# An expert-routed feed-forward kernel: a shorter opening and another order of the steps within a tile

## The chip, the cores and the metric

The kernel runs on one core of a Trainium2 chip. Time is device microseconds of one execution, lower is better. The core has TensorE (matrix products into the accumulation memory PSUM), VectorE, ScalarE and GpSimd, each with its own queue of instructions, and SyncE, which here only issues DMAs. The engines wait for one another by semaphores.

## The reference, cut to what matters

```python
# cond layer: one 256x256 matrix per batch b, mixed from 8 matrices
w_bot = einsum('bg,got->bot', y, weight * mask)
xc = einsum('bnt,bot->bno', x, w_bot) + bias          # x: (2, 1024, 256)
# feed-forward, 8 experts, the best of the gate takes each token
top1 = argmax(xc @ gate_w.T + gate_b)
y_e = relu(xc @ w1[e].T + b1[e]) @ w2[e].T + b2[e]    # 256 -> 1024 -> 256
out = x + (y_e of the token's expert)
```

2048 tokens, 8 experts, all float32 at the interface.

## The kernel before

**Opening.** TensorE computes the cond matrices, the gate's logits and the rows xc of all 16 token tiles; VectorE finds the expert of each token and builds tables: `tok_of_slot` (which token sits in which slot; slots are grouped by expert and padded to tiles of 128) and `tile_plan` (for each slot tile its expert, and how many weight chunks are to be split by then). Semaphore `routed` says that tok_of_slot is there, `experts_known` that the plans are. ScalarE copies the rows out of PSUM (`rows_ready`), and SyncE stores them to DRAM in five stores (`rows_stored[0..4]`, in `both_rows`, beside the input x). SyncE also loads the expert weights in 32 chunks of 512 KB (`load_chunk(e, q)`, four for each expert: two of w1, two of w2). Chunks 0 to 3 are loaded early, chunks 4 to 7 between the row stores, the others from the time when the first gather is in, three in flight. `confirm` waits for a chunk and raises `landed`. TensorE also spreads b2 over the partitions in the opening (line 864), and ScalarE scales it into `b2_all` (line 491).

**Split chunks.** Every float32 product is done with three float16 products: x = high + low, w = high + low, and high·high + high·low + low·high. ScalarE makes the high half of a chunk (`high_late`, line 487), VectorE then makes the low half (`low_late`, line 606). Chunks 4 to 31 are split in the tile loop, as the plan says (usually two per tile; `split_chunks`).

**Tile loop.** 21 slot tiles are used in this run (up to 23 are possible; of the last ones each step stands in a branch). For tile i, with b = i % 2:

- GpSimd gathers the tile's rows by `tok_of_slot` into one of six places of `rows_in` (line 402, `x_in`), and scatters the results to `out` (line 407). Gather i+5 is issued behind scatter i, and waits for the scatter that used its place before.
- TensorE: `turn_x(i)` transposes the rows into PSUM (line 886), `layer1(i)` does 48 matmuls into the two PSUM banks of `ps_h[b]` (line 898), `layer2(i)` 24 matmuls into `ps_y[b]` (line 914).
- ScalarE: `seed_h(i)` writes b1 into the banks of `ps_h[b]` (line 507) and first waits until VectorE's `h_lo` of tile i-2 has read them; `x_hi(i)` makes the high half of x (line 499); `h_hi(i)` applies relu, in two halves (line 521); `seed_y(i)` writes b2 into `ps_y[b]` (line 514).
- VectorE: `w1_copy(i)` puts the expert's w1 into place (line 688; left out where it is there already), `x_lo(i)` (line 706) and `h_lo(i)`, in two halves (line 714), make the low halves, `y_out(i)` adds layer 2 to the input rows (line 719), which lets the scatter go.

The order within the iteration of tile i is written out by hand for each engine:

```python
# TensorE:  turn_x(i+1), layer1(i), layer2(i-1)
# ScalarE:  x_hi(i+1), splits, plan, seed_h(i+1), h_hi(i) (2 halves), seed_y(i)
# VectorE:  w1_copy(i+1), x_lo(i+1), y_out(i-2), splits, plan, h_lo(i) (2 halves)
```

Layer 1 of tile i waits for w1_copy(i), x_lo(i) and seed_h(i); layer 2 for the halves of h_lo and for seed_y. Each engine keeps its order whatever the others do.

Of the kernel before, what the change touches and what calls it, by code (L numbers as in the profile page):

```python
# [28 lines left out]
ALU = mybir.AluOpType  # L29
ACT = mybir.ActivationFunctionType  # L30
# [6 lines left out]
P = 128  # L37
B, S, D = 2, 1024, 256
# [28 lines left out]
IN_FLIGHT = 3  # L67
WARM = 8
EP = 32
# [5 lines left out]
def build(nc, x_t, x_rows, cond_y, cond_w, cond_mask, cond_bias, gate_t, gate_b, w_all, b1, b2, out):  # L75
    both_rows = nc.dram_tensor("both_rows", [TOK, 2 * D], F32, kind="Internal").ap()
    with ExitStack() as ctx:
        def sb(name, shape, dt=F32):
            return ctx.enter_context(nc.sbuf_tensor(name, shape, dt))

        def sem(name):
            return ctx.enter_context(nc.semaphore(name))
# [52 lines left out]
        b2_all = sb("b2_all", [P, E, D])  # L135
        b2_rows = sb("b2_rows", [E, D])
        y_all = sb("y_all", [P, B * G])
# [53 lines left out]
        ps_wbot1 = psum[:, 4, :]  # L191
        ps_b2 = [psum[:, 1 + n, :] for n in range(E // 2)]
        ps_count, ps_tok = psum[:, 0, E * TT:2 * E * TT], psum[:, 0, 2 * E * TT:2 * E * TT + ST]
# [22 lines left out]
        y_seeded = sem("y_seeded")  # L216
        b2_ps = sem("b2_ps")
        b2_ready = sem("b2_ready")
        h_seeded = sem("h_seeded")
# [94 lines left out]
        def _(sp):  # L314
# [25 lines left out]
            for q in range(CPE):  # L340
                load_chunk(0, q)
            for q in range(CPE):
                confirm(q, 1)
            for n in range(len(STORES)):
                store_rows(n)
                if n < CPE - 1:
                    load_chunk(1, n)
            load_chunk(1, CPE - 1)
            for q in range(CPE):
                confirm(q, LOADED // CPE)  # L350

            sp.wait_ge(x_in[0], 16)
            sp.wait_ge(wbot0_ready, 1)
            sp.wait_ge(wbot1_ready, 1)
            sp.wait_ge(rows_ps, TT)
            for n in range(len(STORES)):
                sp.wait_ge(rows_stored[n], 16)
            for q in range(IN_FLIGHT):
# [68 lines left out]
        def _(act):  # L427
# [5 lines left out]
            act.dma_start(gate_bias[:, :], gate_b).then_inc(ld_small, 16)  # L433
            act.dma_start(b2_rows[:, :], b2).then_inc(ld_b2, 16)
            act.wait_ge(consts, 1)
# [52 lines left out]

            for n in range(E // 2):
                act.wait_ge(b2_ps, n + 1)  # L490
                a.mul(b2_all[:, 2 * n:2 * n + 2, :].rearrange("p a n -> p (a n)"), ps_b2[n], WSCALE * WSCALE).then_inc(b2_ready, 1)
            act.wait_ge(experts_known, 1)
# [17 lines left out]
            def seed_y(i, b, e):  # L510

                if late(i, 2):
                    act.wait_ge(y_ready, i - 1)
                a.copy(ps_y[b], b2_all[:, bass.ds(e, 1), :].rearrange("p a n -> p (a n)")).then_inc(y_seeded, 1)  # L514

            def h_hi(i, b):
                if late(i, 2):
                    act.wait_ge(y_ps, i - 1)
                for q in range(2):
                    act.wait_ge(h_ps, 2 * i + q + 1)  # L520
                    a.activation(hT[:, b, 0, q * HALF:(q + 1) * HALF], ps_h[b][q], ACT.Relu).then_inc(hhi_ready, 1)  # L521

# [3 lines left out]
            act.wait_ge(primed, 1)  # L526
            act.wait_ge(b2_ready, E // 2)
            seed_h(0, 0, plan.next_expert)
# [4 lines left out]
            def tile(i, b, r, turn, plan):  # L533
                if_used(act, used, i + 1, lambda: x_hi(i + 1, 1 - b))
                if_used(act, used, i + 2, lambda: split_chunks(act, high_late, plan.goal, plan.next_goal))
                next_plan = following_plan(act, i, plan)
                if_used(act, used, i + 1, lambda: seed_h(i + 1, 1 - b, plan.next_expert))
                if_used(act, used, i, lambda: h_hi(i, b))
                if_used(act, used, i, lambda: seed_y(i, b, plan.expert))
                return next_plan  # L540
# [4 lines left out]
        def _(dve):  # L545
# [164 lines left out]

            def h_lo(i, b):
                for q in range(2):
                    dve.wait_ge(hhi_ready, 2 * i + q + 1)
                    v.scalar_tensor_tensor(hT[:, b, 1, q * HALF:(q + 1) * HALF], ps_h[b][q], 0.0,  # L714
                                           hT[:, b, 0, q * HALF:(q + 1) * HALF], ALU.max, ALU.subtract).then_inc(hlo_ready, 1)

# [15 lines left out]
            with dve.Else():  # L732
                dve.nop()
            low(2)
            low(3)
            x_lo(0, 0)
            for n in range(FIRST_STORES, len(STORES)):
# [8 lines left out]
            def tile(i, b, r, turn, plan):  # L746
                if_used(dve, used, i + 1, lambda: w1_copy(i + 1, 1 - b, plan))
                if_used(dve, used, i + 1, lambda: x_lo(i + 1, 1 - b))
                if late(i, 2):
                    if_used(dve, used, i - 2, lambda: y_out(i - 2, b, (r - 2) % RING))  # L750
                if_used(dve, used, i + 2, lambda: split_chunks(dve, low_late, plan.goal, plan.next_goal))
                next_plan = following_plan(dve, i, plan)
                if_used(dve, used, i, lambda: h_lo(i, b))
                return next_plan
# [6 lines left out]
        def _(pe):  # L761
# [95 lines left out]
            for t in range(TT):  # L857
                pe.wait_ge(tok_rhs_ready, t + 2)
                last = t_.matmul(ps_tok, oh_slot[:, t, :], tok_rhs[:, t, :], start=(t == 0), stop=(t == TT - 1))
            last.then_inc(tok_ps, 1)  # L860
            pe.wait_ge(rows_ready, TT)
            pe.wait_ge(ld_b2, 16)
            for e in range(E):
                last = t_.matmul(ps_b2[e // 2][:, e % 2 * D:(e % 2 + 1) * D], ident[0:E, e:e + 1].to_broadcast([E, P]), b2_rows[:, :],
                                 start=(e % 2 == 0), stop=(e % 2 == 1), skip_group_check=True)
                if e % 2 == 1:
                    last.then_inc(b2_ps, 1)
            for bank in (5, 6):
# [101 lines left out]
```

## Time and profile before

| | |
|---|---|
| median of 3 runs | 185.2 us (183.8 to 189.07) |
| the profiled execution | 183.17 us |
| its span, first to last instruction | 181.4 us |
| busy share: TensorE matmul / weight load | 89% / 75% |
| VectorE, ScalarE, GpSimd | 67%, 60%, 33% |

A busy share is an average over a stage that prepares (up to about 45 us), a stage in which chunks are split, and a stage in which they are not, and says little about what comes last in any of them.

### The profile page before, as it was taken

How to read it: one execution, taken by the hardware profiler on the slowest of the kernel's cores; microseconds unless marked ns; L12 is line 12 of the kernel's file. 1: busy time of each engine (PE TensorE's matmuls, PEld its weight loads, DVE VectorE, ACT ScalarE, POOL GpSimd, SP SyncE). 2: the span in 40 equal slices, each digit the busy share in tenths (PEclk: the TensorE clock that was granted, in tenths of full speed). 3: DMA queues.
4: the chain of work that ended last, by engine and by line, in shares of the span. 5: the costliest groups of instructions: out<-in, count | busy, mean ns of one | idle time of the engine just before them, and what ended most of it. 6: DMA issues, size and time to landing. Idle time of an engine off the chain costs nothing.

```text
span 181.4 us, 6237 instructions
## 1 busy us (share of the span) xinstructions
PE 161.4 (89%) x1790; PEld 136.2 (75%) x1791; DVE 121.3 (67%) x226; ACT 109.6 (60%) x197; POOL 59.8 (33%) x59
## 2 busy tenths in 40 slices
PE   5799899998689999997996999999999999999720
PEld 2247688733589999895974999999998999888610
DVE  0495999858678979899999427879774334543100
ACT  2607987241898899699975439988765543553000
POOL 8200000038600333264097526444535323222220
PEclk9999999958999999999999699999999999999997
DMA  3999999937997888789952220122212212010000
GB/s 80 359 409 408 400 374 302 401 151 175 355 345 251 302 274 260 256 245 347 300 219 71 60 60 18 37 58 87 54 57 72 75 51 61 29 34 31 4 34 0
DMA packets 13657, 32.22 MB, mean 178 GB/s; under 512 B 2611, under 2 KB 6843, under 8 KB 13632
## 3 DMA queue, kind: packets, MB, share of 16 engines
q1 hardware_dynamic: 8144, 23.34, 37.0%
q0 software_dynamic: 2688, 6.30, 11.2%
q10 hardware_dynamic: 2800, 2.27, 3.7%
q8 instruction: 13, 0.21, 0.4%
q14 instruction: 12, 0.10, 0.2%
HBM read 29.02 MB, written 6.95 MB: 198 GB/s over the span
## 4 chain that ended last, share of the span: by engine, by line
PE 42%; DMA 9%; issue 4%; POOL 3%; ACT 3%; ACTq 2%; DVE 1%; DVEq 0%; POOLq 0%
PE psum L914 21%; PE psum L898 20%; DMA rows_in<-both_rows,tok_of_slot 6%; DMA out<-rows_in,tok_of_slot 4%; POOL out L407 3%; PE psum L886 2%; ACT hT L521 1%; ACT wsp L487 1%; DVE rows_in L719 1%; ACT psum L507 1%; ACTq L487 1%; DVE hT L714 0%; ACTq L280 0%; ACTq L269 0%; ACTq L279 0%
## 5 line engine op out<-in xcount | busy, mean ns | idle before, releaser
L898 PE MATMUL psum<-xs,stage 128*128 128x128 f16 x1008 | 61.5, 222 | 1.2 <-issue 0.8
L898 PEld LDWEIGHTS psum<-xs,stage 128*128 128x128 f16 x1008 | 59.3, 99 | 2.6 <-issue 2.2
L914 PE MATMUL psum<-wsp,hT 128*128 x504 | 58.6, 273 | 1.6 <-issue 1.1
L914 PEld LDWEIGHTS psum<-wsp,hT 128*128 128x128 f16 x504 | 47.5, 98 | 8.7 <-issue 2.8
L407 POOL DMA_INDIRECT out<-rows_in,tok_of_slot x21 | 27.4, 1303 | 73.3 <-DVE rows_in L719 69.1
L402 POOL DMA_INDIRECT rows_in<-both_rows,tok_of_slot x21 | 27.9, 1329 | 41.8 <-issue 39.1
L714 DVE SCALAR_TENSOR_TENSOR hT<-psum,hT 128x512 f16<-128x512 f32 x42 | 27.1, 684 | 14.6 <-ACT hT L521 14.4
L606 DVE SCALAR_TENSOR_TENSOR wsp<-wsp x28 | 32.8, 1218 | 5.4 <-ACT wsp L487 5.0
L487 ACT ACTIVATE wsp<-wsp x28 | 27.8, 1048 | 3.9 <-issue 2.6
L507 ACT ACTIVATE psum<-b_col 128x1024 f32 x21 | 21.3, 1016 | 10.5 <-issue 8.6
L521 ACT ACTIVATE hT<-psum 128x512 f16<-128x512 f32 x42 | 22.6, 583 | 6.3 <-PE psum L898 6.2
L499 ACT ACTIVATE xs<-psum,bias_col 128x128 f16<-128x128 f32 x42 | 13.2, 365 | 19.6 <-PE psum L886 18.9
L706 DVE SCALAR_TENSOR_TENSOR xs<-psum,bias_col,xs 128x128 f16<-128x128 f32 x42 | 12.7, 344 | 10.8 <-ACT xs L499 9.2
L688 DVE COPY stage<-wsp 128x4096 f16 (+1 forms) x11 | 13.4, 1220 | 3.3 <-issue 2.0
L886 PE MATMUL psum<-ident,rows_in 128*128 128x128 f32 x42 | 8.3, 280 | 5.5 <-DMA rows_in<-both_rows,tok_of_slot 5.5
L719 DVE SCALAR_TENSOR_TENSOR rows_in<-psum,rows_in 128x256 f32<-128x256 f32 x21 | 8.7, 414 | 6.3 <-PE psum L914 6.3
L793 PE MATMUL psum<-stage,wsp 128*128 128x256 f16 x96 | 10.8, 273 | 0.7 <-issue 0.7
L793 PEld LDWEIGHTS psum<-stage,wsp 128*128 128x128 f16 x96 | 9.3, 98 | 1.9 <-issue 0.9
L886 PEld LDWEIGHTS psum<-ident,rows_in 128*128 128x128 f32 x42 | 5.0, 140 | 7.3 <-DMA rows_in<-both_rows,tok_of_slot 6.8
L820 PE MATMUL psum<-ones_h 128*128 128x512 bf16 x24 | 8.7, 537 | 1.9 <-POOL ones L377 1.9
L829 PE MATMUL psum<-wsp,hT 128*128 128x512 f32 x16 | 7.3, 602 | 1.1 <-ACT hT L439 1.1
L514 ACT COPY psum<-b_all 128x256 f32 x21 | 8.0, 383 | 0.3 <-DVE rows_in L719 0.3
(104 smaller groups left out, 90.9 us busy)
## 6 DMA issues: line engine op xcount, KB each, us to landing
wsp<-w_all SPq DMA_DIRECT2D x32, 512.0 KB
wsp<-cond_w SPq DMA_DIRECT2D x4, 512.0 KB, 6.8
wsp<-x_t SPq DMA_DIRECT2D x2, 1024.0 KB, 10.8
both_rows<-x_rows ACTq DMA_DIRECT2D x2, 1024.0 KB, 11.8
both_rows<-stage SPq DMA_DIRECT2D x1, 768.0 KB, 5.3
both_rows<-stage SPq DMA_DIRECT2D x1, 512.0 KB, 5.9
both_rows<-stage SPq DMA_DIRECT2D x1, 384.0 KB, 6.0
rows_in<-both_rows,tok_of_slot POOLq DMA_INDIRECT x21, 5.3
```

The source lines that it names most:

```text
L402: g.indirect_dma_start(rows_in[:, i % RING, :], None, both_rows, token(i), bounds_check=TOK - 1, oob_is_err=False).then_inc(x_in[i % RING] ...
L407: g.indirect_dma_start(out, token(i), res[:, i % RING, :], None, bounds_check=TOK - 1, oob_is_err=False).then_inc(stored[i % RING], 16)
L487: a.mul(hi_of(m + EARLY), place32(m + EARLY + AHEAD), WSCALE).then_inc(hi_ready, 1)
L507: a.mul(psum[:, 1 + 2 * b:3 + 2 * b, :].rearrange("p q (c n) -> p (q c) n", n=P), b1_col[:, bass.ds(e * KH, KH)].unsqueeze(2).to_broadcast ...
L521: a.activation(hT[:, b, 0, q * HALF:(q + 1) * HALF], ps_h[b][q], ACT.Relu).then_inc(hhi_ready, 1)
L606: v.scalar_tensor_tensor(lo_of(m + EARLY), place32(m + EARLY + AHEAD), WSCALE, hi_of(m + EARLY), ALU.mult, ALU.subtract).then_inc(lo_late, 1)
L688: v.tensor_copy(w1s[:, b, :], wsp[:, bass.ds(expert * (CPE * 2 * CH), CPL * 2 * CH)]).then_inc(w1_ready, 1)
L714: v.scalar_tensor_tensor(hT[:, b, 1, q * HALF:(q + 1) * HALF], ps_h[b][q], 0.0, hT[:, b, 0, q * HALF:(q + 1) * HALF], ALU.max, ALU.subtrac ...
L793: last = t_.matmul(ps_rows[t % 4], x16[:, xp, k, t * P:(t + 1) * P], w_t[:, b, wp, k * D:(k + 1) * D], start=(k + xp + wp == 0), stop=(k = ...
L886: last = t_.transpose(ps_xT[b][:, k * P:(k + 1) * P], xg[:, r, k * P:(k + 1) * P], ident[:, :])
L898: last = t_.matmul(o, w1s[:, b, w:w + P], xs[:, b, xp, k * P:(k + 1) * P], start=False, stop=(c % 4 == 3 and k == KD - 1 and wp == 1), ski ...
L914: last = t_.matmul(ps_y[b], hT[:, b, hp, c * P:(c + 1) * P], w, start=False, stop=(c == KH - 1 and w is low), skip_group_check=True)
```

## The change

Opening: b2 is loaded by one DMA that repeats it over the 128 partitions, on SyncE's queue behind chunks 0 to 3; TensorE's b2 matmuls and ScalarE's four copies go, and `seed_y` multiplies by the scale instead of copying. Chunks 4 to 7 are loaded behind the last row store: two as soon as all stores have landed, one after gather 0 and one after gather 1; chunk 8 and later ones after gather 2. TensorE gets more matmuls whose result isn't used (`WARM` 10 for 8, one between each two of the 16 token matmuls, six for two before `primed`, 24 and 4 for 16 before the loop), and no longer waits for the stores. VectorE does x_lo(0) in front of the low halves of chunks 2 and 3.

Tile loop, the new orders within the iteration of tile i:

```
TensorE:  layer1(i), turn_x(i+1), layer2(i-1)
ScalarE:  seed_h(i+1), splits, plan, h_hi(i) first half, x_hi(i+1), h_hi(i) second half, seed_y(i)
VectorE:  y_out(i-2), w1_copy(i+1), splits, plan, h_lo(i) first half, x_lo(i+1), h_lo(i) second half
```

```diff
-WARM = 8
+WARM = 10
@@ SyncE
             for q in range(CPE):
                 load_chunk(0, q)
+            sp.dma_start(b2_all[:, :, :], b2.partition_broadcast(P)).then_inc(ld_b2, 16)
             for q in range(CPE):
                 confirm(q, 1)
             for n in range(len(STORES)):
                 store_rows(n)
-                if n < CPE - 1:
-                    load_chunk(1, n)
-            load_chunk(1, CPE - 1)
-            for q in range(CPE):
-                confirm(q, LOADED // CPE)
-
-            sp.wait_ge(x_in[0], 16)
-            sp.wait_ge(wbot0_ready, 1)
-            sp.wait_ge(wbot1_ready, 1)
             sp.wait_ge(rows_ps, TT)
             for n in range(len(STORES)):
                 sp.wait_ge(rows_stored[n], 16)
+            load_chunk(1, 0)
+            load_chunk(1, 1)
+            sp.wait_ge(x_in[0], 16)
+            load_chunk(1, 2)
+            sp.wait_ge(x_in[1], 16)
+            load_chunk(1, 3)
+            for q in range(CPE):
+                confirm(q, LOADED // CPE)
+            sp.wait_ge(x_in[2], 16)
+            sp.wait_ge(wbot0_ready, 1)
+            sp.wait_ge(wbot1_ready, 1)
@@ ScalarE
-            act.dma_start(b2_rows[:, :], b2).then_inc(ld_b2, 16)
...
-            for n in range(E // 2):
-                act.wait_ge(b2_ps, n + 1)
-                a.mul(b2_all[:, 2 * n:2 * n + 2, :].rearrange("p a n -> p (a n)"), ps_b2[n], WSCALE * WSCALE).then_inc(b2_ready, 1)
...
-                if_used(act, used, i + 1, lambda: x_hi(i + 1, 1 - b))
+                if_used(act, used, i + 1, lambda: seed_h(i + 1, 1 - b, plan.next_expert))
                 if_used(act, used, i + 2, lambda: split_chunks(act, high_late, plan.goal, plan.next_goal))
                 next_plan = following_plan(act, i, plan)
-                if_used(act, used, i + 1, lambda: seed_h(i + 1, 1 - b, plan.next_expert))
-                if_used(act, used, i, lambda: h_hi(i, b))
+                if_used(act, used, i, lambda: h_hi(i, b, 0))
+                if_used(act, used, i + 1, lambda: x_hi(i + 1, 1 - b))
+                if_used(act, used, i, lambda: h_hi(i, b, 1))
                 if_used(act, used, i, lambda: seed_y(i, b, plan.expert))
@@ VectorE
+            x_lo(0, 0)
             low(2)
             low(3)
-            x_lo(0, 0)
...
-                if_used(dve, used, i + 1, lambda: w1_copy(i + 1, 1 - b, plan))
-                if_used(dve, used, i + 1, lambda: x_lo(i + 1, 1 - b))
                 if late(i, 2):
                     if_used(dve, used, i - 2, lambda: y_out(i - 2, b, (r - 2) % RING))
+                if_used(dve, used, i + 1, lambda: w1_copy(i + 1, 1 - b, plan))
                 if_used(dve, used, i + 2, lambda: split_chunks(dve, low_late, plan.goal, plan.next_goal))
                 next_plan = following_plan(dve, i, plan)
-                if_used(dve, used, i, lambda: h_lo(i, b))
+                if_used(dve, used, i, lambda: h_lo(i, b, 0))
+                if_used(dve, used, i + 1, lambda: x_lo(i + 1, 1 - b))
+                if_used(dve, used, i, lambda: h_lo(i, b, 1))
@@ TensorE
-            pe.wait_ge(ld_b2, 16)
-            for e in range(E):
-                last = t_.matmul(ps_b2[e // 2][:, e % 2 * D:(e % 2 + 1) * D], ident[0:E, e:e + 1].to_broadcast([E, P]), b2_rows[:, :],
...
-            for bank in (5, 6):
+            for bank in range(1, 7):
...
-            pe.wait_ge(routed, 1)
-            for n in range(len(STORES)):
-                pe.wait_ge(rows_stored[n], 16)
-            keep_clock_up(16)
+            keep_clock_up(24)
             pe.wait_ge(experts_known, 1)
...
+            pe.wait_ge(routed, 1)
             turn_x(0, 0, 0, 1)
+            keep_clock_up(4)
 
             def tile(i, b, r, turn, plan=None):
+                if_used(pe, used, i, lambda: layer1(i, b))
                 if_used(pe, used, i + 1, lambda: turn_x(i + 1, 1 - b, (r + 1) % RING, turn + (1 if r == RING - 1 else 0)))
-                if_used(pe, used, i, lambda: layer1(i, b))
                 if late(i, 1):
                     if_used(pe, used, i - 1, lambda: layer2(i - 1, 1 - b))
```

## Rows read from the trace of the kernel before

**Rows 1.** The page's part 4, the chain that ended last, shares by line

```profile
PE psum L914 21%; PE psum L898 20%; DMA rows_in<-both_rows,tok_of_slot 6%; DMA out<-rows_in,tok_of_slot 4%; POOL out L407 3%; PE psum L886 2%; ACT hT L521 1%; ACT wsp L487 1%; DVE rows_in L719 1%; ACT psum L507 1%; ACTq L487 1%; DVE hT L714 0%; ACTq L280 0%; ACTq L269 0%; ACTq L279 0%
```

**Rows 2.** Timeline of TensorE: start us, duration us, line, operation, [idle before <-releaser]

```profile
107.39 2.84 PE L898 MATMUL psum<-xs,stage 128*128 128x128 f16 x48
...
112.91 2.84 PE L898 MATMUL psum<-xs,stage 128*128 128x128 f16 x48
...
129.49 2.84 PE L898 MATMUL psum<-xs,stage 128*128 128x128 f16 x48
```

**Rows 3.** The same timeline, turns that waited, starts of layer 1

```profile
50.62 0.44 PE L886 MATMUL psum<-ident,rows_in 128*128 128x128 f32 x2 [1.87 <-DMA rows_in<-both_rows,tok_of_slot]
50.89 2.84 PE L898 MATMUL psum<-xs,stage 128*128 128x128 f16 x48
...
85.96 0.44 PE L886 MATMUL psum<-ident,rows_in 128*128 128x128 f32 x2 [1.27 <-DMA rows_in<-both_rows,tok_of_slot]
...
99.98 0.44 PE L886 MATMUL psum<-ident,rows_in 128*128 128x128 f32 x2 [1.98 <-DMA rows_in<-both_rows,tok_of_slot]
100.25 4.47 PE L898 MATMUL psum<-xs,stage 128*128 128x128 f16 x48
```

**Rows 4.** Timeline of VectorE, one tile with two splits, and a later h_lo

```profile
68.34 1.22 DVE L688 COPY stage<-wsp 128x4096 f16 x1
69.47 0.60 DVE L706 SCALAR_TENSOR_TENSOR xs<-psum,bias_col,xs 128x128 f16<-128x128 f32 x2
70.00 0.41 DVE L719 SCALAR_TENSOR_TENSOR rows_in<-psum,rows_in 128x256 f32<-128x256 f32 x1
...
72.77 1.29 DVE L714 SCALAR_TENSOR_TENSOR hT<-psum,hT 128x512 f16<-128x512 f32 x2
...
94.37 1.28 DVE L714 SCALAR_TENSOR_TENSOR hT<-psum,hT 128x512 f16<-128x512 f32 x2
```

**Rows 5.** Timeline of ScalarE: a seed_h that waited, a later pair of splits

```profile
95.92 1.03 ACT L507 ACTIVATE psum<-b_col 128x1024 f32 x1 [1.81 <-DVE hT L714]
...
108.62 2.00 ACT L487 ACTIVATE wsp<-wsp  x2 [0.31 <-issue]
110.53 1.00 ACT L507 ACTIVATE psum<-b_col 128x1024 f32 x1
```

**Rows 6.** Timeline of VectorE, the low halves of that pair

```profile
110.15 2.36 DVE L606 SCALAR_TENSOR_TENSOR wsp<-wsp  x2 [0.87 <-ACT wsp L487]
```

**Rows 7.** Timeline of TensorE in the opening

```profile
33.05 4.89 PE L864 MATMUL psum<-b_rows,ident 8*128 8x256 f32 x16
...
45.70 3.04 PE L898 MATMUL psum<-xs,stage 128*128 128x128 f16 x48 [0.78 <-issue]
```

**Rows 8.** Timeline of VectorE from low(0) to the w1 copy of tile 1

```profile
37.99 2.36 DVE L600 SCALAR_TENSOR_TENSOR wsp<-wsp 128x1024 f16<-128x1024 f32 x2 [1.85 <-issue]
40.65 1.23 DVE L688 COPY stage<-wsp 128x4096 f16<-128x4096 f16 x1 [0.30 <-DVE wsp L600]
...
44.99 0.61 DVE L706 SCALAR_TENSOR_TENSOR xs<-psum,bias_col,xs 128x128 f16<-128x128 f32 x2 [0.85 <-ACT xs L499]
47.25 1.23 DVE L688 COPY stage<-wsp 128x4096 f16 x1 [1.65 <-issue]
```

**Rows 9.** Gather 0, the last row store; issue-to-landing times of both_rows, of rows_in

```profile
39.05 1.22 POOL L402 DMA_INDIRECT rows_in<-both_rows,tok_of_slot  x1 [33.61 <-issue]
...
31.95 0.55 SPq L337 DMA_DIRECT2D both_rows<-stage  x1
...
DMA to landing us min/median/max: 3.4/6.0/13.5
...
DMA to landing us min/median/max: 3.4/5.3/7.9
```

**Rows 10.** Windows: length, busy us by engine, granted TensorE clock, DMA share, GB/s

```profile
32.00:36.00 4.00, 4.00 (x19) 3.10 (x20) 3.41 (x22) 1.19 (x2) 0.00 (x0) 0.93 1.05 402
...
38.00:39.00 1.00, 1.00 (x3) 0.30 (x2) 1.00 (x1) 0.57 (x1) 0.00 (x0) 0.50 0.16 66
...
101.00:102.00 1.00, 1.00 (x12) 1.00 (x10) 0.80 (x3) 0.26 (x2) 0.52 (x1) 0.50 0.00 0
```

More of the change, by code:

```diff
@@ L135, in build @@
         b2_all = sb("b2_all", [P, E, D])
-        b2_rows = sb("b2_rows", [E, D])
         y_all = sb("y_all", [P, B * G])
@@ L191, in build @@
         ps_wbot1 = psum[:, 4, :]
-        ps_b2 = [psum[:, 1 + n, :] for n in range(E // 2)]
         ps_count, ps_tok = psum[:, 0, E * TT:2 * E * TT], psum[:, 0, 2 * E * TT:2 * E * TT + ST]
@@ L216, in build @@
         y_seeded = sem("y_seeded")
-        b2_ps = sem("b2_ps")
-        b2_ready = sem("b2_ready")
         h_seeded = sem("h_seeded")
@@ L513, in seed_y, with h_hi @@
                     act.wait_ge(y_ready, i - 1)
-                a.copy(ps_y[b], b2_all[:, bass.ds(e, 1), :].rearrange("p a n -> p (a n)")).then_inc(y_seeded, 1)
-            def h_hi(i, b):
-                if late(i, 2):
+                if not late(i, 1):
+                    act.wait_ge(ld_b2, 16)
+                a.mul(ps_y[b], b2_all[:, bass.ds(e, 1), :].rearrange("p a n -> p (a n)"),
+                      WSCALE * WSCALE).then_inc(y_seeded, 1)
+            def h_hi(i, b, q):
+                if q == 0 and late(i, 2):
                     act.wait_ge(y_ps, i - 1)
-                for q in range(2):
-                    act.wait_ge(h_ps, 2 * i + q + 1)
-                    a.activation(hT[:, b, 0, q * HALF:(q + 1) * HALF], ps_h[b][q], ACT.Relu).then_inc(hhi_ready, 1)
+                act.wait_ge(h_ps, 2 * i + q + 1)
+                a.activation(hT[:, b, 0, q * HALF:(q + 1) * HALF], ps_h[b][q], ACT.Relu).then_inc(hhi_ready, 1)
             used = load_used(act)
@@ L526, in _ @@
             act.wait_ge(primed, 1)
-            act.wait_ge(b2_ready, E // 2)
             seed_h(0, 0, plan.next_expert)
@@ L709, in x_lo, with h_lo @@
                 last.then_inc(xlo_ready, 1)
[L711 to L715, printed above, removed]
+            def h_lo(i, b, q):
+                dve.wait_ge(hhi_ready, 2 * i + q + 1)
+                v.scalar_tensor_tensor(hT[:, b, 1, q * HALF:(q + 1) * HALF], ps_h[b][q], 0.0,
+                                       hT[:, b, 0, q * HALF:(q + 1) * HALF], ALU.max, ALU.subtract).then_inc(hlo_ready, 1)
             def y_out(i, b, r):
@@ L859, in _ @@
                 last = t_.matmul(ps_tok, oh_slot[:, t, :], tok_rhs[:, t, :], start=(t == 0), stop=(t == TT - 1))
-            last.then_inc(tok_ps, 1)
-            pe.wait_ge(rows_ready, TT)
-            pe.wait_ge(ld_b2, 16)
-            for e in range(E):
-                last = t_.matmul(ps_b2[e // 2][:, e % 2 * D:(e % 2 + 1) * D], ident[0:E, e:e + 1].to_broadcast([E, P]), b2_rows[:, :],
-                                 start=(e % 2 == 0), stop=(e % 2 == 1), skip_group_check=True)
-                if e % 2 == 1:
-                    last.then_inc(b2_ps, 1)
-            for bank in (5, 6):
+                if t == TT - 1:
+                    last.then_inc(tok_ps, 1)
+                else:
+                    t_.matmul(psum[:, 3, 0:D], ones_h[:, :], ones_h[:, :].unsqueeze(1).to_broadcast([P, 2, P]),
+                              start=True, stop=True)
+            pe.wait_ge(rows_ready, TT)
+            for bank in range(1, 7):
                 last = t_.matmul(psum[:, bank, :], ones_h[:, :], ones_h[:, :].unsqueeze(1).to_broadcast([P, 4, P]),
```

## The prediction

> **What bounds the kernel now.** I read the chain that ended last first: the longest pieces are TensorE's, layer 2 with 21% and layer 1 with 20% of the span, and DMA of gathered rows follows with 6% [rows 1]. Next came TensorE's timeline. Tile 10 starts layer 1 at 107.39 and tile 11 at 112.91, so one tile takes 5.52 us, and that is TensorE's own work with no gap: turn, layer 1, layer 2 [rows 2]. From layer 1 of tile 0 (45.70) [rows 7] to layer 1 of tile 14 (129.49) [rows 2] are 83.8 us. Fourteen such tiles less the layer 2 that tile 0 lacks (about 2.6) would be 74.7, so some 9 us are stalls, nearly all before tile 10. The places stand in [rows 3]: TensorE waits 1.87, 1.27 and 1.98 us for a gather in front of a turn, and after the last one layer 1 takes 4.47 us where it usually takes 2.84. The last two tiles before it split four chunks each, which adds the rest.
>
> Then VectorE and ScalarE, because the change reorders them. In a tile that copies w1 and splits two chunks, VectorE runs without a gap from 68.34 to the next copy at 73.97 (72.77 plus two halves of 0.60): 5.6 us [rows 4]. So through the tiles that split chunks VectorE is as full as TensorE. It keeps up only because everything that it waits for is ready: ScalarE makes the high halves of the chunks at the beginning of the tile, right behind x_hi, while VectorE is at the copy, x_lo and y_out, and the seed of h comes behind them (108.62 two splits, 110.53 the seed) [rows 5]. 28 chunks are split in this stage: two in each of tiles 0 to 5, four in tiles 6 and 7, none in 8 and 9, two in 10 to 13.
>
> **The opening, part by part.** Last gone is TensorE's b2 work: 16 matmuls, 4.89 us [rows 7], then ScalarE's four copies. None of it is last now: layer 1 of tile 0 at 45.70 follows x_lo(0), 44.99 to 45.60 [rows 7, 8], which follows gather 0, issued at 39.05 [rows 9]. GpSimd starts it when the last row store has landed. Now those stores are queued between chunk loads; the last is issued at 31.95, and with the median of 6.0 us to landing [rows 9] it lands at 37.95, 1.1 before the gather starts. After the change only b2 is ahead of them (1 MB, at the 402 GB/s that the queues moved from 32 to 36 us [rows 10] 2.6 us of DMA time, spent before the stores are due), and the 2 MB of chunks 4 to 7 are behind. Those 2 MB were 5.2 us at that rate, of which 3.1 can be had: the last store can be issued 0.5 earlier, at 31.4, as the chunk load in front of it goes, and lands 3.4 us later, the shortest landing of these queues [rows 9]. Gather 0 then goes 1.1 behind that, at 35.9, lands the median 5.3 us later [rows 9] at 41.2, and turn, x_hi and x_lo follow (0.4 + 0.65 + 0.65). VectorE's own path allows no more: low(0) cannot start before the tables are made, 37.99, low(0), low(1) and the w1 copy end at 41.88 [rows 8], x_lo 0.6 later, at 42.5. I add 0.3 for the 15 extra warm matmuls that stand between the token matmuls (bounds 0 and 1). So layer 1 of tile 0 starts at about 43.1 in place of 45.7, a gain of 2.6. Bounds: 3.0 gained where the gather is early, nothing where it takes 7.9 us, because chunks 4 and 5 are now issued in the same moment as gather 0.
>
> WARM 10 costs two matmuls of 512 columns (under 0.5 us each, four times the columns of a layer-1 matmul, 2.68 / 48 = 0.056, at half clock) while the first cond matmul waits for its weights: nothing. The longer warming (24 and 4 in place of 16) lies in the wait for gather 0. At full clock 24 times 0.22 from about 35 end at 40.2; at the half clock at which this stretch ran before (granted 0.50 at 38 us [rows 10]) they would end at 45 and eat the gain. I take full clock, as the b2 matmuls, in which the clock fell, are gone, and the denser matmuls before them ran at 1.00. The b2 seed with a factor is still one ScalarE operation of 0.38 us: nothing. Chunk 8 is now requested after gather 2 (some 44 to 47 us in place of 42.6) and needed past 58: nothing.
>
> In tile 0 low(2) and low(3) move behind x_lo(0). VectorE then has 2.3 (those two), 1.14 (w1 copy), 2.3 (two splits), 0.6 (h_lo, first half), 0.53 (x_lo(1)), and tile 1 can start 7.0 us after tile 0, at 50.1; before it was 50.89 [rows 3]. The idle 1.65 us in front of the first copy [rows 8] I take as hidden behind the two lows.
>
> **The tile loop.** TensorE's turn behind layer 1 gives a gather 2.9 us more before it is missed, and y_out as VectorE's first step starts the scatter, and so the next gather, some 1.5 to 5 us earlier. The later gather waits (1.27 + 1.98 = 3.3) and the slow layer 1 behind them (1.6) go [rows 3]. What is late next is the point of the whole sum.
>
> ScalarE's order is now seed_h(i+1), splits, first half of h_hi(i), x_hi(i+1), second half, seed_y. seed_h(i+1) waits for the last h_lo of tile i-1, since it writes the same PSUM banks. VectorE's order is y_out, w1 copy, splits, h_lo first half, x_lo(i+1), h_lo second half. So the last h_lo of one tile releases seed_h, seed_h stands in front of the high halves, these release VectorE's low halves, and those stand in front of the next h_lo and of x_lo, for which layer 1 of the next tile waits. That is a closed loop through two engines, once per tile:
> - last h_lo ends to seed_h starts: 94.37 + 1.28 = 95.65 [rows 4] to 95.92 [rows 5], 0.27
> - seed_h: 1.01 with 0.05 overlapped by the next, 0.95 [rows 5]
> - first high half: 1.05 (two are 2.00 with the same overlap) [rows 5]
> - its end (108.62 + 1.05 = 109.67) to VectorE's low half (110.15), 0.48 [rows 5, 6]
> - two low halves, 2.36 [rows 6]
> - h_lo first half 0.60, x_lo 0.53 (69.47 to 70.00), h_lo second half 0.69 (two are 1.29) [rows 4]
>
> Together 6.93 us, against 5.52 of TensorE: 1.4 us lost in each such tile. y_out and the w1 copy (0.33 + 1.14) fit under seed_h and the high half (2.75), so the copy no longer matters. Before, the seed sat behind the splits, and the loop from h_lo over seed_h and h_hi back to h_lo was about 3.1 us. With four chunks the low halves take 2.26 more (ScalarE's, at 0.95 each, stay ahead of VectorE's 1.13): 9.2 us. A tile that splits nothing is TensorE's again: turn ends 3.05 after the start, x_hi 3.7, x_lo 4.4, under 5.52.
>
> The sum: tile 0 at 43.1, tile 1 at 50.1. Tiles 1 to 5, five times 6.93, 34.6: tile 6 at 84.7. Tiles 6 and 7, 18.4: 103.1. Tiles 8 and 9 at 5.52: 114.1. Tile 10 follows a tile in which VectorE had been early, 5.8; tiles 11 to 13, 20.8: tile 14 at 140.7. Before it was 129.49 [rows 2]. So 11.2 later. Behind tile 13 no chunk is left and the rest, from 129.49 to the end of the span at 181.4, keeps its length.
>
> One more term is the clock. After 1.98 us idle it was granted 0.50, and layer 1 ran 4.47 in place of 2.84, 1.6 more [rows 3, 10]. In the four-chunk tiles TensorE will stand 3.6 us. Behind tile 6 a slow layer 1 disappears in the loop's own slack; in tile 8, where TensorE is the bound again, it costs 1.6. Bounds: 0 (the 1.87 us idle at 48.7 cost no clock) and 4 (some in two-chunk tiles too). I take 1.6, as 3.6 us is longer than the gap that did it. "TensorE: Matmul & The Clock Gate" in the Trainium skill, part 1, says that the throttled state is the default and activity releases it; by that rule the gaps cost clock, and a kernel with the same gaps and no clock cost would be 1.6 us below my sum.
>
> The profiled execution took 183.17 us with a span of 181.4, so 1.8 us lie around it. 183.2 + 11.2 + 1.6 = 196.0 us. The median of the three runs is 185.2, the lowest 183.8; the profiled one is near the lowest, so a median may lie 1 to 2 us over the sum. I state 196, which by the same distance would be 5.8% over that median.
>
> **Rivals.** First, the loop doesn't bind and the change does what its order suggests (faster). For it speaks that each wait alone is short, and that the gather waits and the opening are real. Then tile 14 would start at 43.1 + 14 times 5.52 - 2.6 + 2 times 2.4 for the four-chunk tiles of VectorE (7.9 us each) = 122.6, 6.9 earlier than 129.49: 176 us. It decides if the part of the loop in front of the first low half (0.27 + 0.95 + 1.05 + 0.48 = 2.75) were hidden, that is if the high halves didn't wait for seed_h. The order written in the code speaks against it. 13%.
>
> Second, the loop binds but with shorter hand-overs (0.27 and 0.48 down to 0.1 each: 6.4 us a tile, 11 tiles, 6 us less), no clock loss and the full gain of the opening: 188 to 190. 8%.
>
> Third, the clock stays low: 1.4 us idle in each tile and a half clock in many. Layer 1 at 4.3, turn 0.4 and layer 2 at 2.6 to 4 are more than 6.93, so each tile grows by 0.4 to 2. Against it: 1.27 us idle cost no clock in [rows 3]. 202 to 208. 7%.
>
> Fourth, the opening gives nothing (gather 0 held up by chunks 4 and 5, or warming at half clock), the loop as forecast: 199. It lies in my range and takes 12% of the 72% that the forecast has.
>
> **Chances and range.** Forecast with its bounds, 191 to 201: 72%. About 2% is what a measurement of this kernel tells from no change. Slower by over 2% (above 188.9): 72 + 7 and half of the second rival's 8, less a little, 80%. Within 2%: 7%. Faster: 13%. The range that leaves out the first and most of the third rival is 188 to 201.
>
> **What would show it.** In the profile after: ScalarE's seed_h idle before it with VectorE's h_lo as releaser in tiles 2 to 7; VectorE's low halves waiting 1 to 2 us for ScalarE's in every splitting tile; layer 1 starts 6.9 us apart there and 5.5 elsewhere; no turn waiting for a gather; layer 1 of tile 0 near 43; VectorE's busy share lower. The prediction is wrong if layer 1 starts stay 5.6 apart in tiles 2 to 5, or if seed_h starts long before the last h_lo of the tile before has ended.

## The result and the profile after

The changed kernel takes 197.95 us (median of 10 runs), the kernel before 184.59 us; the ratio is 1.088, 95% interval 1.082 to 1.094. The forecast was 196 with a range of 188 to 201, slower. The profiled execution took 198.44 us with a span of 196.6 (before 183.17 and 181.4). The ratio compares undisturbed runs alone, without one of 572 us after the change and the longer ones (up to 189 us) of the kernel before, and so it lies above the 1.072 of the two medians.

Engine shares first. The page's part 1 after the change: TensorE is as long busy as before (161.3 us against 161.4), over a longer span, and VectorE (120.8 against 121.3) and ScalarE (107.2 against 109.6) have slightly less to do. So no work was added; the 15 us by which the span grew are waits.

```profile
PE 161.3 (82%) x1807; PEld 135.1 (69%) x1808; DVE 120.8 (61%) x226; ACT 107.2 (55%) x193; POOL 52.9 (27%) x59
```

The list of waits after (who waited, for whom: us in total, times, longest) names the new one. Behind two waits of GpSimd, ScalarE's seed of h (line 505) waits 27.9 us for VectorE's h_lo (line 713), and VectorE's low halves wait 14.1 us for ScalarE's high halves. Before, the seed's wait for h_lo was one single gap of 1.81 us [rows 5].

```profile
ACT psum L505 <- DVE hT L713: 27.9, 19, 2.7
...
DVE wsp L606 <- ACT wsp L488: 14.1, 6, 3.1
```

TensorE's timeline after (start, duration, line, [idle before <-releaser]). Starts of layer 1 are now 6.77 us apart in a tile with two splits (79.13 to 85.90), 9.05 with four (85.90 to 94.95), against 5.52 in [rows 2]. The idle 1.09 stands in front of layer 1, not in front of the turn: after tile 0 no turn waits for a gather any more, so the waits of [rows 3] are gone, and others took their place.

```profile
42.32 0.41 PE L881 MATMUL psum<-ident,rows_in 128*128 128x128 f32 x2 [2.47 <-DMA rows_in<-both_rows,tok_of_slot]
...
44.13 2.84 PE L893 MATMUL psum<-xs,stage 128*128 128x128 f16 x48 [0.54 <-issue]
46.81 0.39 PE L881 MATMUL psum<-ident,rows_in 128*128 128x128 f32 x2
51.32 4.47 PE L893 MATMUL psum<-xs,stage 128*128 128x128 f16 x48 [4.12 <-DVEq L699]
...
79.13 2.84 PE L893 MATMUL psum<-xs,stage 128*128 128x128 f16 x48 [1.09 <-issue]
81.81 0.39 PE L881 MATMUL psum<-ident,rows_in 128*128 128x128 f32 x2
82.03 2.78 PE L909 MATMUL psum<-wsp,hT 128*128 x24
85.90 2.84 PE L893 MATMUL psum<-xs,stage 128*128 128x128 f16 x48 [1.09 <-issue]
...
94.95 4.28 PE L893 MATMUL psum<-xs,stage 128*128 128x128 f16 x48 [3.36 <-issue]
...
104.00 2.84 PE L893 MATMUL psum<-xs,stage 128*128 128x128 f16 x48 [1.74 <-issue]
...
142.84 2.84 PE L893 MATMUL psum<-xs,stage 128*128 128x128 f16 x48 [1.09 <-issue]
```

The loop can be walked along in the two other timelines of the same tile. VectorE:

```profile
78.94 0.68 DVE L713 SCALAR_TENSOR_TENSOR hT<-psum,hT 128x512 f16<-128x512 f32 x1
79.54 0.41 DVE L718 SCALAR_TENSOR_TENSOR rows_in<-psum,rows_in 128x256 f32<-128x256 f32 x1
79.87 1.22 DVE L688 COPY stage<-wsp 128x4096 f16 x1
82.33 2.36 DVE L606 SCALAR_TENSOR_TENSOR wsp<-wsp  x2 [1.24 <-issue]
84.60 0.68 DVE L713 SCALAR_TENSOR_TENSOR hT<-psum,hT 128x512 f16<-128x512 f32 x1
85.20 0.60 DVE L706 SCALAR_TENSOR_TENSOR xs<-psum,bias_col,xs 128x128 f16<-128x128 f32 x2
85.72 0.68 DVE L713 SCALAR_TENSOR_TENSOR hT<-psum,hT 128x512 f16<-128x512 f32 x1
```

ScalarE:

```profile
79.88 1.03 ACT L505 ACTIVATE psum<-b_col 128x1024 f32 x1 [1.45 <-DVE hT L713]
80.84 1.99 ACT L488 ACTIVATE wsp<-wsp  x2
82.73 0.58 ACT L521 ACTIVATE hT<-psum 128x512 f16<-128x512 f32 x1
83.77 0.62 ACT L497 ACTIVATE xs<-psum,bias_col 128x128 f16<-128x128 f32 x2 [0.46 <-remote]
```

The last h_lo ends at 79.62; the seed starts at 79.88 (0.26), the first high half at 80.84 (0.96) and ends at about 81.89, the low halves start at 82.33 (0.44), h_lo at 84.60 (2.27), x_lo at 85.20 (0.60), the second h_lo at 85.72 (0.52) and ends at 86.40 (0.68). Together 6.78 us, and layer 1 of the next tile starts 0.1 behind x_lo, at 85.90. The 1.24 us in front of the low halves are named "issue", though what the code lets them wait for is the high half that ends 0.44 before them: the releaser column misses it, the two timelines side by side don't. In tiles without a w1 copy the low halves waited 2.4 to 3.1 us; the forecast had 1 to 2.

### The profile page after: what moved, and what is told of

Its sections match the earlier page's. It is cut to its first block, busy times and chain, and to the rows that moved or that the text cites. A ratio compares the mean times of both kernels' runs of the same rounds, so it can differ in the third digit from the quotient of the medians.

```text
span 196.6 us, 6276 instructions
## 1 busy us (share of the span) xinstructions
PE 161.3 (82%) x1807; PEld 135.1 (69%) x1808; DVE 120.8 (61%) x226; ACT 107.2 (55%) x193; POOL 52.9 (27%) x59
## 4 chain that ended last, share of the span: by engine, by line
PE 48%; issue 12%; DVE 4%; DVEq 3%; ACT 3%; ACTq 2%; POOL 0%; POOLq 0%
PE psum L893 24%; PE psum L909 22%; PE psum L881 3%; DVE hT L713 2%; ACT wsp L488 2%; DVEq L265 1%; DVE xs L706 1%; ACTq L488 1%; ACT hT L521 1%; POOL out L409 0%; DVEq L606 0%; ACT xs L497 0%; ACTq L275 0%; ACTq L276 0%; DVE wsp L606 0%
## 5 line engine op out<-in xcount | busy, mean ns | idle before, releaser
L893 PE MATMUL psum<-xs,stage 128*128 128x128 f16 x1008 | 62.7, 224 | 19.4 <-issue 12.0
L909 PEld LDWEIGHTS psum<-wsp,hT 128*128 128x128 f16 x504 | 48.2, 98 | 10.4 <-issue 4.5
L409 POOL DMA_INDIRECT out<-rows_in,tok_of_slot x21 | 23.4, 1114 | 99.5 <-DVE rows_in L718 89.6
L606 DVE SCALAR_TENSOR_TENSOR wsp<-wsp x28 | 32.8, 1220 | 21.5 <-ACT wsp L488 14.1
L505 ACT ACTIVATE psum<-b_col 128x1024 f32 x21 | 21.6, 1027 | 35.6 <-DVE hT L713 27.9
L713 DVE SCALAR_TENSOR_TENSOR hT<-psum,hT 128x512 f16<-128x512 f32 x42 | 28.7, 683 | 13.7 <-ACT hT L521 11.3
L404 POOL DMA_INDIRECT rows_in<-both_rows,tok_of_slot x21 | 24.9, 1185 | 37.8 <-issue 37.8
L521 ACT ACTIVATE hT<-psum 128x512 f16<-128x512 f32 x42 | 24.8, 591 | 8.4 <-PE psum L893 5.2
L688 DVE COPY stage<-wsp 128x4096 f16 (+1 forms) x11 | 13.4, 1218 | 1.3 <-issue 0.7
L820 PE MATMUL psum<-ones_h 128*128 128x512 bf16 x38 | 10.8, 445 | 1.9 <-POOL ones L379 1.9
L820 PEld LDWEIGHTS psum<-ones_h 128*128 128x128 bf16 x38 | 4.1, 109 | 6.8 <-issue 2.2
L514 ACT ACTIVATE psum<-b_all 128x256 f32 x21 | 8.3, 398 | 0.0
```

What stands on the lines that cost most here:

```text
L404: g.indirect_dma_start(rows_in[:, i % RING, :], None, both_rows, token(i), bounds_check=TOK - 1, oob_is_err=False).then_inc(x_in[i % RING] ...
L409: g.indirect_dma_start(out, token(i), res[:, i % RING, :], None, bounds_check=TOK - 1, oob_is_err=False).then_inc(stored[i % RING], 16)
L505: a.mul(psum[:, 1 + 2 * b:3 + 2 * b, :].rearrange("p q (c n) -> p (q c) n", n=P), b1_col[:, bass.ds(e * KH, KH)].unsqueeze(2).to_broadcast ...
L606: v.scalar_tensor_tensor(lo_of(m + EARLY), place32(m + EARLY + AHEAD), WSCALE, hi_of(m + EARLY), ALU.mult, ALU.subtract).then_inc(lo_late, 1)
L820: t_.matmul(psum[:, 6, :], ones_h[:, :], ones_h[:, :].unsqueeze(1).to_broadcast([P, 4, P]), start=True, stop=True)
L893: last = t_.matmul(o, w1s[:, b, w:w + P], xs[:, b, xp, k * P:(k + 1) * P], start=False, stop=(c % 4 == 3 and k == KD - 1 and wp == 1), ski ...
```

## The experiments

All times are medians, with the ratio to the kernel before and its 95% interval. The kernel before had a median of 184.69 us beside the first four experiments and of 184.92 beside the last four (experiments 5 to 8).

### 1. The seed behind the splits

```diff
-                if_used(act, used, i + 1, lambda: seed_h(i + 1, 1 - b, plan.next_expert))
                 if_used(act, used, i + 2, lambda: split_chunks(act, high_late, plan.goal, plan.next_goal))
                 next_plan = following_plan(act, i, plan)
+                if_used(act, used, i + 1, lambda: seed_h(i + 1, 1 - b, plan.next_expert))
```

> The changed kernel with one line moved: ScalarE writes the seed of h behind the chunk splits, as before the change. Loop theory (last h_lo, seed, high half, low halves, h_lo, x_lo, h_lo form one loop of 6.77 us): the loop opens, layer 1 starts come 5.6 to 5.9 us apart in tiles 1 to 5 and 10 to 13 and some 8 in tiles 6 and 7, so 11 tiles give back about 1 us each: 198.0 falls to 185 to 188 us. Rival (the loss is from TensorE's turn behind layer 1, which lets x_hi and x_lo come late): the starts stay near 6.8 apart and the time within 2 us of 198.

Measured 185.77 us, ratio 1.014 (1.005 to 1.023). One line gives back 12.2 us, where the change had cost 13.4 by the medians and 15.2 by the profiled spans (181.4 before, 196.6 after, 184.2 here). TensorE's turn is still behind layer 1, so the rival falls. TensorE's starts of layer 1 in this kernel, tiles 1 to 8:

```profile
51.30 4.47 PE L893 MATMUL psum<-xs,stage 128*128 128x128 f16 x48 [4.12 <-DVE xs L706]
...
58.45 2.84 PE L893 MATMUL psum<-xs,stage 128*128 128x128 f16 x48
...
64.03 2.84 PE L893 MATMUL psum<-xs,stage 128*128 128x128 f16 x48
...
70.09 2.84 PE L893 MATMUL psum<-xs,stage 128*128 128x128 f16 x48 [0.37 <-issue]
...
75.61 2.84 PE L893 MATMUL psum<-xs,stage 128*128 128x128 f16 x48
...
81.38 2.84 PE L893 MATMUL psum<-xs,stage 128*128 128x128 f16 x48
...
89.23 4.47 PE L893 MATMUL psum<-xs,stage 128*128 128x128 f16 x48 [2.16 <-issue]
...
96.95 2.84 PE L893 MATMUL psum<-xs,stage 128*128 128x128 f16 x48 [0.41 <-issue]
```

From 58.45 to 81.38 the four tiles take 5.6, 6.1, 5.5 and 5.8 us, and the four-chunk ones 7.85 and 7.72. ScalarE's wait for h_lo falls from 27.9 to 8.5 us.

### 2. The expert's number loaded ahead of layer 1

```diff
             def tile(i, b, r, turn, plan=None):
+                e = expert_of(i - 1) if late(i, 1) else None
                 if_used(pe, used, i, lambda: layer1(i, b))
...
-                    if_used(pe, used, i - 1, lambda: layer2(i - 1, 1 - b))
+                    if_used(pe, used, i - 1, lambda: layer2(i - 1, 1 - b, e))
```

> The changed kernel, but TensorE's load of the expert's number into a register stands in front of layer 1 and not between the turn and layer 2. In the changed kernel x_hi starts 1.4 to 1.6 us after the turn ends wherever layer 2 follows at once, and tiles without splits take 5.9 in place of 5.52 us. If the register load behind the turn holds back the turn's signal: x_hi starts 0.1 us after the turn, tiles 8, 9 and 14 to 20 take 5.55, the tiles with splits stay at 6.8: 3 us less, 195. Rival (the delay has another cause, such as layer 2 itself): no change, 198.

Measured 197.99 us, ratio 1.081 (1.071 to 1.090): no change. x_hi stayed 1.5 to 1.6 us behind the turn where ScalarE was free. The register load was not the cause; experiment 5 found it.

### 3. The opening alone

The edit: the changed kernel with the three `tile` functions of the kernel before (ScalarE's and VectorE's orders, and TensorE's turn in front of layer 1).

> The opening of the changed kernel with the tile loop of the kernel before, on all three engines. Forecast from the two traces: layer 1 of tile 0 starts at 44.1 in place of 45.7, the gather waits between tiles stay or move. 1.6 us under the kernel before: 183. Rival (the early chunks only shift the waits): the same as before, 184.6, or 1 to 2 us more because chunks and gathers collide.

Measured 184.80 us, ratio 1.008 (1.002 to 1.014). The opening's gain is there and is given back. Layer 1 of tile 0 starts at 44.77, of tile 1 at 49.04 (before 50.89), of tile 5 at 71.84 (before 73.66); but of tile 9 at 100.95 (before 100.25), since the turns of tiles 6, 8, 9 and 10 wait 0.46, 0.97, 1.68 and 3.33 us for their gathers. Up to there VectorE's y_out came 1.3 to 2.1 us earlier than in the kernel before, and the gathers were issued 0.6 to 2.1 us earlier, but gathers 9 and 10 took longer to land. Gather 10 was issued at 93.86 (before 95.62), and its turn could start only at 100.52 (before 99.98): 6.7 us in place of 4.4. Gather 9 took 8.3 us in place of at most 6.3. The expert chunks, which the new opening asks for later, were still being loaded then: SyncE issued the last of them at about 94 us, against 89 before. The windows of both kernels (length, busy us by engine, granted clock, DMA share, GB/s), the kernel before first:

```profile
96.00:98.00 2.00, 2.00 (x19) 1.54 (x16) 2.00 (x5) 2.00 (x4) 1.70 (x1) 1.00 0.03 10
```

```profile
96.00:98.00 2.00, 1.18 (x11) 0.81 (x9) 2.00 (x3) 0.47 (x2) 1.32 (x1) 1.00 0.92 279
```

The time came out as the rival said, the same as before, and these rows fit a collision of chunks and gathers as the reason. No run moved the chunks back alone, so that isn't shown.

### 4. The kernel before, seed first

```diff
+                if_used(act, used, i + 1, lambda: seed_h(i + 1, 1 - b, plan.next_expert))
                 if_used(act, used, i + 1, lambda: x_hi(i + 1, 1 - b))
                 if_used(act, used, i + 2, lambda: split_chunks(act, high_late, plan.goal, plan.next_goal))
                 next_plan = following_plan(act, i, plan)
-                if_used(act, used, i + 1, lambda: seed_h(i + 1, 1 - b, plan.next_expert))
```

> The kernel before with one line moved: ScalarE writes the seed of h first in each iteration. Loop theory: last h_lo ends, 0.27, seed 0.95, x_hi 0.92 to the first high half, 1.05, 0.48, two low halves 2.36, both h_lo 1.29: 7.3 us per tile with two splits in place of 5.6, 9.6 with four. 7.3 - 5.6 over 10 tiles and 1.7 for each of the two four-chunk tiles: 17 to 20 us slower than before, 202 to 205. Rival (the seed's wait is short and hidden): within 2 us of 184.6.

Measured 195.08 us, ratio 1.063 (1.048 to 1.077). That line alone, in the kernel before, makes it 10 us slower by the medians (12 by the profiled spans): the direction holds, the size was 7 to 10 us too high. ScalarE's timeline shows the period, 6.80 and 6.79, in place of the 7.3 that I had added up: behind x_hi the first high half follows after 0.50, not 0.92. The 0.92 came from tiles in which x_hi itself had waited, and there a gap of about 0.3 us follows it.

```profile
61.84 1.03 ACT L507 ACTIVATE psum<-b_col 128x1024 f32 x1 [2.46 <-DVE hT L714]
62.80 0.61 ACT L499 ACTIVATE xs<-psum,bias_col 128x128 f16<-128x128 f32 x2
63.30 2.00 ACT L487 ACTIVATE wsp<-wsp  x2
...
68.64 1.03 ACT L507 ACTIVATE psum<-b_col 128x1024 f32 x1 [2.08 <-DVE hT L714]
...
75.43 1.03 ACT L507 ACTIVATE psum<-b_col 128x1024 f32 x1 [2.08 <-DVE hT L714]
```

And here layer 1 doesn't wait for the end of the loop but for x_lo at its beginning. In tiles 10 to 12 the starts of layer 1 are 5.56, 5.54 and 5.51 apart although two chunks are split in each, and only behind them come 6.00 and 6.99: most likely TensorE's lead takes up most of a short run of such tiles.

### 5. The gather behind x_hi

```diff
             def gather(i):
                 if i >= RING:
                     pool.wait_ge(stored[i % RING], 16 * (i // RING))
+                if i >= RING:
+                    pool.wait_ge(xhi_ready, i - 1)
```

> The changed kernel; GpSimd issues gather i only when ScalarE has finished x_hi of tile i-2. In the changed kernel x_hi came 1.4 to 1.6 us after its turn just in the tiles in which GpSimd began a gather within 0.4 us of the turn's end, and 0.04 us after it in those without one. If the gather's issue is what holds the turn's signal back: x_hi 0.04 to 0.15 us after the turn everywhere ScalarE is free, tiles 8, 9 and 14 to 17 at 5.5 to 5.6 in place of 5.9, splitting tiles unchanged at 6.8: 2 to 2.5 us less, 195.5. Rival (coincidence, layer 2 behind the turn is the cause): no change, 198, x_hi still 1.5 late in those tiles.

Measured 196.66 us, ratio 1.074 (1.062 to 1.087), against 197.95 without it and a forecast of 195.5. The two intervals overlap, so the gain rests on the timelines, and they are clear. In the changed kernel, all engines in tile 8: the turn ends at 107.07, GpSimd begins a gather at 107.13, and x_hi, for which ScalarE is free since 106.63, starts at 108.53.

```profile
106.03 0.60 ACT L521 ACTIVATE hT<-psum 128x512 f16<-128x512 f32 x1 [0.26 <-issue]
...
106.68 0.39 PE L881 MATMUL psum<-ident,rows_in 128*128 128x128 f32 x2
106.90 2.78 PE L909 MATMUL psum<-wsp,hT 128*128 x24
107.13 1.04 POOL L404 DMA_INDIRECT rows_in<-both_rows,tok_of_slot  x1 [0.30 <-issue]
108.53 0.62 ACT L497 ACTIVATE xs<-psum,bias_col 128x128 f16<-128x128 f32 x2 [1.90 <-PE psum L881]
```

With the gather moved, the same tile:

```profile
106.58 0.39 PE L883 MATMUL psum<-ident,rows_in 128*128 128x128 f32 x2
106.81 2.78 PE L911 MATMUL psum<-wsp,hT 128*128 x24
107.03 0.63 ACT L499 ACTIVATE xs<-psum,bias_col 128x128 f16<-128x128 f32 x2 [0.49 <-PE psum L883]
...
108.52 1.04 POOL L406 DMA_INDIRECT rows_in<-both_rows,tok_of_slot  x1 [1.79 <-ACT xs L499]
```

x_hi now follows 0.03 to 0.06 us behind the turn's end in every tile in which ScalarE is free, and tiles 8 and 9 take 5.52 in place of 5.90 and 5.84, tile 14 too (5.92 before), and tile 10 takes 5.75 in place of 6.79. Tiles 16 and later stay at 5.9 to 6.1, so their excess is something else. It stands on TensorE itself, between the turn and layer 2: layer 2 starts 0.6 to 0.8 us after the turn's start from tile 16 on, and 0.22 to 0.26 in tiles 2 to 14 at full clock. In the changed kernel, tile 17:

```profile
163.28 0.39 PE L881 MATMUL psum<-ident,rows_in 128*128 128x128 f32 x2
164.07 2.79 PE L909 MATMUL psum<-wsp,hT 128*128 x24 [0.40 <-issue]
```

From tile 16 on each step stands in a branch. In experiment 2, with the register load moved away, layer 2 starts 0.22 us after the turn's start in these tiles too, but TensorE then stands 0.2 to 0.4 us in front of layer 1, and tiles 18 and 19, where x_hi came promptly, still take 5.9. So most likely the time is TensorE's own and not a wait for data; that the branches make it is not shown.

### 6 and 8. Both edits; then the low halves of chunks 2 and 3 in front of x_lo(0)

> Both: the seed of h behind the splits (185.8 alone) and the gather behind x_hi. If the gather's issue is the cause of the late signals, tiles 10 to 17 lose some 0.3 each: 183.5. If not: 185.8, or more where a gather becomes late.

Experiment 6 is experiment 1 with the edit of experiment 5. Measured 184.61 us, ratio 1.004 (0.998 to 1.011): 1.2 under experiment 1 where 2.3 was forecast, and not separable from it by these runs.

Experiment 8, against experiment 6:

```diff
-            x_lo(0, 0)
             low(2)
             low(3)
+            x_lo(0, 0)
```

> As the kernel with both, and low(2) and low(3) in front of x_lo(0) again. VectorE idled 1.3 us there. If the two lows behind x_lo(0) cause the 4.1 us gap in front of layer 1 of tile 1 (and its half clock): layer 1 of tile 0 at 44.7 in place of 44.1, of tile 1 at 49.8 in place of 51.3 and at full clock, 1.5 to 3 us less than the kernel with both. Rival (tile 1 waits for the chunks 4 and 5): no change or 0.6 more.

Measured 183.95 us, ratio 1.005 (1.001 to 1.010). The forecast for tile 1 failed: its layer 1 starts at 51.79, not 49.8. The VectorE work that had been in the way was gone, but layer 1 of tile 0 ran whole at the low clock, 5.28 us in place of 2.84, after TensorE had stood 3.00 us in front of the turn (2.47 in the changed kernel), so the turn and x_hi of tile 1 came as late. Tile 1 then ran at full clock, and tile 2 starts at 57.31, where experiment 6 has 58.95 and the changed kernel 58.49. The gain of 1.5 to 3 us over experiment 6 did not come: 0.7 by the medians, within the intervals.

### 7. The old loop with y_out first

The edit, against experiment 3:

```diff
+                if late(i, 2):
+                    if_used(dve, used, i - 2, lambda: y_out(i - 2, b, (r - 2) % RING))
                 if_used(dve, used, i + 1, lambda: w1_copy(i + 1, 1 - b, plan))
                 if_used(dve, used, i + 1, lambda: x_lo(i + 1, 1 - b))
-                if late(i, 2):
-                    if_used(dve, used, i - 2, lambda: y_out(i - 2, b, (r - 2) % RING))
```

> The changed opening with the loop of the kernel before (184.8 alone, where its turns wait 0.46, 0.97, 1.68 and 3.33 us for gathers and a slow layer 1 follows), VectorE's y_out in front of the w1 copy and x_lo. If the late scatter is what holds the gathers, the waits shrink by the 1.7 us of the copy and x_lo and the slow layer 1 goes: 180 to 181. Rival (VectorE's backlog of splits holds y_out, wherever it stands in the tile, or the queues are full): 183 to 185.

Measured 181.92 us, ratio 0.986 (0.979 to 0.993): the one version that beats both kernels, by 1.4% the one before. The forecast of 180 to 181 was slightly too low. The profiled execution has a span of 177.8. TensorE's turns wait for a gather three times behind the first, 4.5 us in sum against 6.4 in experiment 3, and the layer 1 behind the last wait is no longer slow:

```profile
82.91 0.44 PE L879 MATMUL psum<-ident,rows_in 128*128 128x128 f32 x2 [0.67 <-DMA rows_in<-both_rows,tok_of_slot]
...
91.21 0.43 PE L879 MATMUL psum<-ident,rows_in 128*128 128x128 f32 x2 [2.52 <-DMA rows_in<-both_rows,tok_of_slot]
...
98.24 0.44 PE L879 MATMUL psum<-ident,rows_in 128*128 128x128 f32 x2 [1.30 <-DMA rows_in<-both_rows,tok_of_slot]
```

What is left of the waits comes with two gathers whose issue takes 4.8 us in place of 1.04, both begun while VectorE makes four low halves in a row:

```profile
79.91 4.62 DVE L605 SCALAR_TENSOR_TENSOR wsp<-wsp  x4
80.64 4.80 POOL L404 DMA_INDIRECT rows_in<-both_rows,tok_of_slot  x1 [0.30 <-issue]
...
87.63 4.62 DVE L605 SCALAR_TENSOR_TENSOR wsp<-wsp  x4
88.35 4.81 POOL L404 DMA_INDIRECT rows_in<-both_rows,tok_of_slot  x1 [0.30 <-issue]
```

The Trainium skill, "SBUF — State Buffer", section "SBUF: two separate sides", says that a VectorE operation with two SBUF inputs and a GpSimd operation that reads SBUF exclude each other for a whole instruction. That the gather, whose indices (`tok_of_slot`) lie in SBUF, waits for the low halves fits it. The other direction doesn't show: in the changed kernel a gather began at 89.04, 0.06 us in front of four low halves, and took 1.04 us, and the low halves beside it took their usual 4.63. No run here moved the low halves away from the gathers.

## Why the prediction was right, step by step

- **The loop.** Forecast 6.93 us a tile from rows of the kernel before, measured 6.78; the four-chunk tiles took 18.1 (18.4). That tiles 1 to 5 took 34.6 us, just as forecast, owes something to luck: the loop was 0.15 shorter in each, and tile 1, with a half-clock layer 1 (7.17), and tile 3 (7.07) made up for it. Experiments 1 and 4 show the cause from both sides: taking the seed's place back in the changed kernel gives 12.2 us, and giving it that place in the old one costs 10 to 12.
- **Gather waits.** Gone after tile 0, as forecast. What was next is the loop.
- **The opening.** Layer 1 of tile 0 at 44.13, forecast 43.1 (the terms given for it add up to 43.2). The last row store had landed only at about 36.0 (SyncE then issued chunk 4, at 36.07), forecast 34.8, and gather 0 was issued at 37.14. The clock held through the warming: TensorE's granted clock was 1.00 from 32 to 44 us, where it was 0.50 before at 38 us [rows 10]. Chunk 8 was requested at 50.14, later than the forecast 44 to 47, and the list of waits shows no engine waiting for it. Experiment 3 adds what I hadn't said: in the old loop this gain is lost again in waits for gathers.
- **The clock term.** Wrong in its place, and it added nothing. I had 1.6 us in tile 8. The falls came in tile 1 (4.12 us idle in front of it) and tile 7 (3.36 us); the first lengthened tile 1 by some 0.4 (7.17 us), the second vanished in the loop's slack, and tile 8 ran at full clock after 1.74 us idle. I had reckoned 3.6 us idle in front of tile 8, but tile 7's slow layer 1 itself filled half of that. The windows of the changed kernel (length, busy us by engine, granted clock, DMA share, GB/s):

```profile
53.00:54.00 1.00, 1.00 (x12) 1.00 (x11) 0.00 (x0) 1.00 (x3) 0.00 (x0) 0.50 0.95 356
...
97.00:98.00 1.00, 1.00 (x12) 1.00 (x11) 0.00 (x0) 1.00 (x2) 0.78 (x1) 0.50 0.59 234
```

- **Tiles without splits.** "A tile that splits nothing is TensorE's again" was wrong by 0.4 us each: 5.90, 5.84 and 5.92 in place of 5.52. The step "x_hi 3.7, x_lo 4.4" took the turn's signal as prompt; it came 1.4 to 1.5 us late while a gather was being issued (experiment 5), and x_lo then ended at 5.8. The same delay is behind the miss of tile 10 (5.8 forecast, 6.79 measured, 5.75 in experiment 5); tiles 11 to 13 were 0.5 shorter than forecast.
- **The tail.** From layer 1 of tile 14 (142.84) to the end are 53.8 us, before 51.9. I had said that it keeps its length. Some 0.7 of the 1.9 are the late signals (experiment 5 has 53.1); most of the rest is TensorE's time between the turn and layer 2 from tile 16 on, which isn't hidden when the short turn stands in front of it. Why it is that long is open.

The errors add up: +1.0 opening, +0.2 tile 0, -0.3 four-chunk tiles, +0.7 tiles 8 and 9, +0.5 tiles 10 to 13, -1.6 clock, +1.9 tail, 2.4 us in all, from 196.0 to 198.4. That the sum lies so close owes something to the clock term, which cancelled part of the others.

The rival that the change does what its order suggests (176) had its pieces in fact, no gather waits and an earlier opening, and lost to one closed loop. The rival "the clock stays low" fell: 1.1 us idle in each tile cost no clock.

## What to carry to other kernels

When an order written out by hand is changed, follow each moved step's waits round until they come back to the same step, across all engines, and add up the durations: a closed loop longer than the bounding engine's tile sets the pace, though every single wait looks short. A step that only prepares the next tile and waits for the last thing of the tile before belongs behind the work that others wait for, not in front of it. And an earlier start is worth only as much as the slowest chain beside it lets through: here 1.8 us of opening went into gather waits until y_out released them earlier.

## What the runs showed of the hardware

- **A late signal.** A gather whose issue on GpSimd begins between 0.35 us before and 0.07 us after the end of the turn, with layer 2 next on TensorE, goes with a late start of x_hi: 1.4 to 1.6 us after the turn's end where ScalarE was free, and 0.8 to 0.9 in experiment 1 where that gather's issue took 2.0 us. TensorE itself isn't delayed. With the gather elsewhere (experiment 5) it is 0.03 to 0.06 us. In the kernel before, with layer 1 behind the turn, gathers begun 0.39 and 0.28 us before its end and 0.06 after it cost nothing (0.12); once, in experiment 3, x_hi came 0.90 late behind one begun 0.54 us before the turn's end. So the gather alone isn't the whole condition. What else it needs wasn't tried.
- **A gather's or scatter's issue** took 1.0 us where it had GpSimd and VectorE to itself. Where it began while VectorE was making low halves, it ended 0.85 to 0.95 us behind the end of one of them, but not always of the last: with two in a row it took up to 2.3 us, with four 4.6 (a scatter of the kernel before, at 90.72) and twice 4.8 (experiment 7), but elsewhere 1.24 (the kernel before, at 85.27), 1.56 (experiment 3, at 83.19) and 2.01 (experiment 1, at 84.64). The ends within a row are estimates from its length.
- **The clock** fell to 0.50 in the layer 1 behind TensorE's waits of 4.12 and 3.36 us in the changed kernel, and behind all others of 2.83 us and more from 40 us on, in any run. Between 1.9 and 2.8 us it went either way: low behind 1.98 us in the kernel before, 2.16 in experiment 1 and 2.35 in experiment 8, full behind 2.47 in the changed kernel (tile 0), 2.52 in experiment 7 and 2.71 in experiment 2. So the length of the wait alone doesn't decide. It didn't fall with 1.06 to 1.39 idle in each of tiles 2 to 5, nor behind 1.74 in tile 8. A layer 1 in which it was low took 3.4 to 5.3 us in place of 2.84.
